# The first layer normalisation of x on GpSimd instead of VectorE, in a fused attention and mixture-of-experts block

### What is the reference?

```python
def _layernorm(x, axis=-1, eps=1e-05):
    m = jnp.mean(x, axis=axis, keepdims=True)
    v = jnp.var(x, axis=axis, keepdims=True)
    return (x - m) / jnp.sqrt(v + eps)

# attention of x over ctx: 16 heads of 32 in 4 groups, keys and values are both ctx
def _L0_xattn_ref(q, k, v, Wc, bc):
    ...
    scores = jnp.einsum('bghsd,bgtd->bghst', qh, kh) * scale
    probs = jax.nn.softmax(scores, axis=-1)
    out = jnp.einsum('bghst,bgtd->bghsd', probs, vh)
    out = out.transpose(0, 3, 1, 2, 4).reshape(b, s, D_MODEL)
    return out @ Wc.T + bc

x = x + jnp.tanh(g_xattn[0]) * _L0_xattn_ref(_layernorm(x, axis=-1), ctx_512, ctx_512, L0_xattn_Wc, L0_xattn_bc)
x = x + jnp.tanh(g_ffn[0]) * _L0_ffn_ref(_layernorm(x, axis=-1), ...)
# _L0_ffn_ref: top-2 of 16 experts (hidden 128) and a shared expert (hidden 512), SiLU-gated
```

### What was edited?

`norm_x` is taken out of VectorE's program and put into GpSimd's, right behind `root_x` of the same batch and ahead of `norm(i - 3, 2)`. Operation, operands and semaphores stay the same.

```diff
@@ gpsimd @@
+            def norm_x(b):
+                u = b % 2
+                need(pool, rs1, b + 1)
+                need(pool, xT_done, b - 1)
+                pool.tensor_scalar(xn[:, u, :], xs[:, b, :], mean1[:, u, 0:1], rstd1[:, u:u + 1],
+                                   ALU.subtract, ALU.mult).then_inc(xn1, 1)
+
@@
                     norm(i - 3, 1)
                 if has(i, 1):
                     root_x(i - 1)
+                    norm_x(i - 1)
@@ vector @@
-            def norm_x(b):
-                u = b % 2
-                need(dve, rs1, b + 1)
-                need(dve, xT_done, b - 1)
-                nc.vector.tensor_scalar(xn[:, u, :], xs[:, b, :], mean1[:, u, 0:1], rstd1[:, u:u + 1],
-                                        ALU.subtract, ALU.mult).then_inc(xn1, 1)
-
@@
                 if has(i, 4):
                     mean_x1(i - 4)
-                if has(i, 1):
-                    norm_x(i - 1)
                 if has(i, 3):
                     save_pT(i - 3, 3)
```

### Where does the old version spend its time?

One profiled execution on the slowest core, in us unless ns is written; L12 is line 12 of the kernel. 1 busy time (PEld: TensorE's weight loads), 2 busy tenths in 40 slices (PEclk: granted clock), 3 DMA queues, 4 the chain that ended last, 5 costly groups with the idle time before them and its releaser, 6 DMA issues.

```text
span 479.5 us, 8514 instructions
## 1 busy us (share of the span) xinstructions
PE 440.6 (92%) x2622; PEld 314.4 (66%) x2622; DVE 286.3 (60%) x662; ACT 210.4 (44%) x748; POOL 182.2 (38%) x206
## 2 busy tenths in 40 slices
PE   3588998998999897998999999999999999999996
PEld 2455665666666553444777777777777588888885
DVE  3489889989988728952333333333333777856513
ACT  2869989898898713000222222222222542212211
POOL 2556675766667400030332233223320077740000
PEclk9989999999999998999999999999999999999999
DMA  6424566322311018846455555554553168850202
GB/s 185 135 64 98 165 194 181 108 67 80 99 46 46 24 44 350 352 182 277 122 165 176 159 158 167 176 160 156 168 168 116 69 189 257 262 171 0 87 0 88
DMA packets 29114, 68.47 MB, mean 143 GB/s; under 512 B 5328, under 2 KB 7376, under 8 KB 28816
## 3 DMA queue, kind: packets, MB, share of 16 engines
q1 hardware_dynamic: 22752, 47.23, 27.8%
q0 software_dynamic: 6320, 20.71, 15.4%
HBM read 47.22 MB, written 20.71 MB: 142 GB/s over the span
## 4 chain that ended last, share of the span: by engine, by line
PE 73%; DVE 12%; ACT 8%; issue 3%; DMA 2%; SPq 1%; DVEq 0%; ACTq 0%
PE bank L616 19%; PE bank L587 18%; PE bank L603 8%; PE bank L392 8%; ACT experts L675 6%; PE bank L433 5%; PE bank L501 3%; PE bank L450 3%; PE bank L438 2%; PE bank L485 2%; DMA ws_down<-wc_t 2%; PE bank L492 1%; DVE experts L819 1%; DVE experts L832 1%; DVE oT_parts L837 1%
## 5 line engine op out<-in xcount | busy, mean ns | idle before, releaser
L371 POOL DMA_INDIRECT gathered<-xn_dram,slot_token x47 | 44.6, 950 | 139.1 <-PE bank L392 106.0
L587 PE MATMUL bank<-experts,shared 128*128 x376 | 92.4, 389 | 1.0 <-DVE xs L1036 0.8
L675 ACT ACTIVATE experts<-bank,experts 128x128 f32<-128x128 f32 x256 | 91.8, 414 | 3.2 <-DVE experts L819 3.2
L587 PEld LDWEIGHTS bank<-experts,shared 128*128 128x128 f32 x376 | 67.6, 189 | 25.1 <-issue 17.8
L334 POOL TENSOR_TENSOR experts<-experts 128x512 f32<-128x512 f32 x64 | 66.3, 1046 | 39.5 <-DVE experts L826 39.5
L392 PE MATMUL bank<-ident,experts 128*128 128x128 f32 x384 | 60.3, 289 | 19.1 <-DVE experts L814 9.5
L392 PEld LDWEIGHTS bank<-ident,experts 128*128 128x128 f32 x384 | 45.1, 146 | 40.4 <-DVE experts L814 12.9
L675 ACT ACTIVATION_READ_ACCUMULATOR experts<-bank,experts 128x1 f32 x256 | 65.2, 255 | 0.0
L616 PE MATMUL bank<-x_parts,ws_parts 128*128 128x512 f32 x264 | 61.7, 391 | 0.0
L741 ACT ACTIVATE silu_c<-bank 128x128 f32<-128x128 f32 x47 | 13.0, 278 | 102.2 <-PE bank L587 102.2
L616 PEld LDWEIGHTS bank<-x_parts,ws_parts 128*128 128x128 f32 x264 | 49.6, 188 | 10.7 <-issue 0.5
(11 more groups left out here) (131 smaller groups left out, 609.8 us busy)
## 6 DMA issues: line engine op xcount, KB each, us to landing
y_dram<-shared SPq DMA_DIRECT2D x47, 256.0 KB, 2.9
xs<-x SPq DMA_DIRECT2D x16, 256.0 KB, 3.3
experts<-keys_t SPq DMA_DIRECT2D x64, 64.0 KB, 1.9
xn_dram<-experts SPq DMA_DIRECT2D x16, 256.0 KB, 3.1
experts<-w_t SPq DMA_DIRECT2D x1, 4096.0 KB, 13.9
out<-xs SPq DMA_DIRECT2D x16, 256.0 KB, 3.0
ws_down<-wc_t SPq DMA_DIRECT2D x1, 1024.0 KB, 8.3
experts<-ctx SPq DMA_DIRECT2D x4, 256.0 KB, 4.3
```

The lines of the kernel that those rows point to most:

```text
L371: pool.indirect_dma_start(gathered[:, t % RING, :], None, xn_dram, bass.IndirectOffsetOnAxis(ap=slot_token[:, t:t + 1].bitcast(U32), axis= ...
L587: mm = pe.matmul(bank[4 + v][:, 0:2 * I], xgT[:, v, c * P:(c + 1) * P], w13[:, bass.ds(expert[t - 1] * DC + c, 1), :], start=(c == 0), sto ...
L675: last = nc.scalar.activation(probs[:, h * P:(h + 1) * P], bank[j][:, g * P:(g + 1) * P], ACT.Exp, bias=neg_max[:, h:h + 1], accum_out=row ...
```

### How long did it take before?

| | |
|---|---|
| time, median of 3 runs | 480.22 us (480.06 to 480.32) |
| profiled execution, its own time | 481.26 us |
| its span | 479.5 us |
| PE busy | 440.6 us (92%) |
| DVE busy | 286.3 us (60%) |
| ACT busy | 210.4 us (44%) |
| POOL busy | 182.2 us (38%) |

### Faster or slower?

Change in run time: +4.8%.

The changed kernel takes 503.64 us (502.73 to 504.39, 4 runs) against 480.27 us before, a ratio of 1.0478 (95% interval 1.0446 to 1.051): 23.4 us slower. From the page of the changed kernel: the span, the busy times, the slices of 1/40 of the span and the chain that ended last, by engine and by line.

A forecast was written before the change was run, and what follows sets the result against it. No engine alone was taken to bound the attention: VectorE, ScalarE and TensorE hand work round in a ring. 14 steps x 0.4 = 5.6 us, less about 0.8, gave +4.8 us, or 485.0 us, range 481.3 to 489.5.

The forecast's parts named there:

- GpSimd has room in total: Attention steps of about 9.3 us: GpSimd, loosest of four engines, has room for one more operation; its place in order matters.
- The operation takes about 1.0 us, from its neighbours of the same size: Moved 128x512 f32 normalisation on GpSimd: put at 1.0 us, from neighbours of 1040 and 1272 ns.
- The delay comes back every step, 0.4 us for an operation of 1.0 us: Attention: late scalings delay group 3's transposes and VectorE's copy, then the next variance; 0.4 us in each of 14 steps.
- VectorE's freed time is worth little, as the wait stands elsewhere: VectorE, relieved of 863 ns a step, idles ahead of its copy of group 3's transposes, which still starts 0.4 us later.
- the row of 863 ns: Profile row of the normalisation on VectorE in the attention: 863 ns a step, to be removed there.
- the strongest way to the other side: GpSimd operation about 0.5 us, or more scaling slack: steps 0.3 us shorter, 476 us; chance of over 0.2% faster 0.12.
- the first steps: Start of the attention, where VectorE also splits weights and gains: about 0.8 us taken off the added time.

### Why the prediction of 485.0 us was right in its mechanism and wrong in its size

**The main cause.** The moved operation takes 2.08 us on GpSimd and stands ahead of two softmax scalings. Behind these, one after the other, come TensorE's transposes, VectorE's copy of them, its further work up to the next variance, and then GpSimd's inverse root and the moved operation again. That is a ring that closes once in each step of the attention (the time from one batch to the next), and the step grew from 9.28 to 10.80 us. Over the 14 steps in which both occur that is 21 us of the 23.4. Beside VectorE's own, unchanged, and with nobody reading its result, the same operation on GpSimd gave 506.7 us. With the subtraction of the mean left out, so that the operation at the same place took 1.04 us instead of 2.08, the kernel took 486.39 us.

**"GpSimd has room in total": right.** With the same 2.07 us operation behind the scalings instead of ahead of them the kernel took 488.49 us against 503.64. So most of the loss hangs on the place, not on the sum of the work. The 7.3 us that are left over 481.14 us go with another wait, 1.22 us a step in which TensorE idles for the normalised x.

**"The operation takes about 1.0 us, from its neighbours of the same size": this is the step that failed.** The neighbours, 1.04 and 1.27 us, were tensor_tensor with one arithmetic step. The moved one is tensor_scalar with two steps, and no row showed that on GpSimd. It took 2.08 us; with one step in the same form 1.57 us. The forecast had a step grow by the operation's length less 0.6 us. With 2.08 in place of 1.0 its own sum would have been 14 x 1.48 less 0.8, 19.9 us more instead of 4.8. The Trainium skill, in "GPSIMD Engine Reference", section "Elementwise — side-by-side cycle accounting", gives 769 ns as the best case for 512 elements in a tight loop. The operation here was far from that best case: 2078 ns, and 1571 ns with one arithmetic step. The range had no room for this: its upper end, 489.5 us, stood for about 1.2 us (9.2 us more over 14 steps is 0.66 each, a step of 9.94, less the 8.7 us that the ring takes without the operation).

**"The delay comes back every step, 0.4 us for an operation of 1.0 us": right.** With an operation of 1.04 us the step grew from 9.28 to 9.72 us, by 0.44, and the kernel took 486.39 against 481.14 us, 5.3 us more where the forecast had 4.8. From there on every further tenth counts whole: step minus operation was 8.68, 8.72 and 8.72 us for operations of 1.04, 1.57 and 2.08 us.

**"VectorE's freed time is worth little, as the wait stands elsewhere": right, and smaller than the row of 863 ns suggests.** With VectorE's operation cut to one column and nothing put on GpSimd the kernel took 478.94 against 480.92 us. The step fell by 0.19 us only: ScalarE's exponentials then make up half (49.8%) of the chain of work that ends last. The gain of 0.3 us a step to 476 us, named as the strongest way to the other side, was not there even in that case. Much of the 863 ns was waiting: VectorE's operation took 0.54 us where GpSimd was idle and 0.93 us beside it.

**A term that the sum did not have.** Three steps of the changed kernel lasted 11.66, 11.89 and 11.97 us instead of 10.80, together 3.1 us more. In them the granted clock of TensorE averaged 0.85 to 0.86 of full speed; in the steps of 10.80 us it was 1.00. With 14 x 1.52 = 21.3 us the sum is 24.4. Some of it comes back. In the fourth of the 14 steps the first of the two scalings began 5.33 us later than before (55.93 against 50.60 us), 0.75 us less than 4 x 1.52; the forecast had taken 0.8 us off for the first steps. In the last of the 14 it began 23.48 us later (167.44 against 143.96), two steps on only 22.78 us later (184.13 against 161.35), which is also by how much the first load of expert weights moved. What adds the last 0.6 us to 23.4 stays open.

### What carries over to other kernels?

Before moving an operation to another engine, find a row of the same instruction, with the same number of arithmetic steps, on that engine; a neighbour of the same size but another form was off by a factor of two here. Then read what stands behind the new place in that engine's order, and follow it until it comes back to the same operation: free time in total did not help this ring, and beyond its slack it lengthened by the full duration of what was put in. The value of relieving the old engine is told by the wait that comes next (here 0.19 us a step), not by the duration of what is taken away.

### What did the runs show of the hardware?

**Length of an operation on GpSimd.** For 128x512 f32 and one tensor read in full: tensor_tensor with a broadcast second operand 1.04 us, tensor_scalar with one step 1.57 us, with two 2.08 us. The second step, with its operand (the mean, one value a partition), costs 0.51 us, 1.0 ns per element of a partition. This one line of the kernel with one step, minimum, median and maximum:

```profile
L340 POOL TENSOR_SCALAR experts<-xs,experts x16: 1569/1571/1579, 5.6 to 155.5; 128x512 f32<-128x512 f32 x16
```

**VectorE and GpSimd beside each other.** Timeline of the kernel before, twice the same VectorE operation and the GpSimd operation ahead of it or beside it:

```profile
20.86 1.27 POOL L340 TENSOR_TENSOR xs<-xs,experts 128x512 f32<-128x512 f32 x1
...
22.40 0.54 DVE L814 TENSOR_SCALAR experts<-xs,experts 128x512 f32<-128x512 f32 x1
...
80.46 1.27 POOL L340 TENSOR_TENSOR xs<-xs,experts 128x512 f32<-128x512 f32 x1
...
81.08 0.93 DVE L814 TENSOR_SCALAR experts<-xs,experts 128x512 f32<-128x512 f32 x1
```

At 22.40 GpSimd had ended at 22.13 and the operation took 0.54 us. At 81.08 it ran beside GpSimd's and ended at 82.01, 0.28 us after GpSimd's end at 81.73. With the extra operation on GpSimd the copy that VectorE kept did the same: it ended at 79.69, 0.28 us after the end of the first scaling at about 79.41, and the two scalings took 2.22 us together instead of 2.04, so each held up the other. An operation of the same kind that began only 0.22 us before GpSimd's end (95.86 us in the kernel before, GpSimd's end at 96.08) kept its 0.54 us. The Trainium skill, "SBUF — State Buffer", section "Who interferes with whom", says that VectorE in one of its 2-port modes, which a tensor_scalar can enter, and GpSimd take a shared pair of ports as an exclusive lock and that the second "fully blocks". The lengths of 0.54 and 0.93 us, and the end 0.28 us behind GpSimd's, agree with that in kind. Which mode the operation ran in, and why 0.28 us of its 0.54 were enough once GpSimd had ended, no row here shows.

**TensorE's clock.** Stretches of the changed kernel. The columns are the stretch, its length, the busy time and number of instructions of PE, PEld, DVE, ACT and POOL, then TensorE's granted clock, the DMA share and GB/s:

```profile
111.00:113.00 2.00, 0.66 (x4) 0.42 (x4) 0.53 (x2) 0.22 (x1) 2.00 (x4) 1.00 0.19 66
113.00:117.00 4.00, 3.89 (x19) 1.87 (x20) 2.20 (x6) 3.92 (x19) 2.15 (x3) 0.57 0.56 164
...
98.15:108.95 10.80, 8.63 (x78) 6.07 (x77) 7.71 (x19) 8.05 (x37) 8.43 (x9) 1.00 0.26 73
108.95:120.84 11.89, 9.98 (x78) 6.47 (x76) 7.85 (x20) 9.18 (x40) 8.46 (x9) 0.86 0.23 68
```

From 111 to 113 us TensorE was busy for 0.66 of 2.00 us, waiting for the scalings; from 113 to 117 it had 0.57 of full speed, mostly the 1.2 GHz level (a level of one half). The eight matmuls of the product with the values took 1.93 us there and 1.07 us a step earlier, and VectorE waited 0.79 us for them, which it had not done a step earlier. In the timeline:

```profile
103.81 1.07 PE L472 MATMUL bank<-experts 128*32 128x512 f32 x8 [0.44 <-DVE experts L833]
...
114.84 1.93 PE L472 MATMUL bank<-experts 128*32 128x512 f32 x8
```

With the operations of 1.04 and 1.57 us no stretch of the attention from 60 us on fell below a clock of 1.00. Idle time alone does not explain the fall: the step before had the same pattern, with TensorE busy for 0.67 of the 2.10 us from 100.20 to 102.30, and its clock stayed at 1.00. What picks three of the 14 steps stays open.
